# Reordering ScalarE's work in a recurrence step: early normalisation, late magnitudes, shorter GpSimd scales, paired bias matmuls

### What is the reference?

```python
xn  = layernorm(x)                                  # x: (4, 2048, 512)
xh  = xn @ w_in + b_in                              # 512 -> 1024
gate_x, gate_a = sigmoid(bdl(xh, w_gx)), sigmoid(bdl(xh, w_ga))
log_a = -8.0 * gate_a * softplus(a_real_param)
a   = exp(complex(log_a, a_imag_param * gate_a))    # magnitude and angle
xc  = gate_x * complex(xh[..., :512], xh[..., 512:])
xc  = sqrt(max(1 - exp(2 * log_a), 1e-6)) * xc
h_t = a_t * h_(t-1) + xc_t                          # along the sequence
y   = concat(h.real, h.imag) @ w_out + b_out
x1  = x + layernorm(y)
# second half: x1 + layernorm((shared FFN + two routed experts) / 2)
```

### Which lines change?

Magnitudes move from the head of ScalarE's step to behind the statistics of x. The fourth square of y and the normalisation of x move ahead of the evacuation. The copy of the high halves moves ahead of the exponentials of the same gate pair. The scale and epsilon of each variance move from GpSimd to ScalarE, so that GpSimd keeps one power for each scale (and for x one product). The bias matmul of even groups comes last and that of odd groups first, so that two bias matmuls stand next to each other.

```diff
             def scale_x(t):
-                pool.wait_ge(x_squares, G * (t - 1))
+                pool.wait_ge(x_vars, t - 1)
                 pool.wait_ge(xn_done, G * t)
                 after_wait(pool)
-                pool.tensor_scalar(x_sc[:, 0], x_ss[:], 1.0 / D, EPS, ALU.mult, ALU.add).then_inc(x_small, 1)
-                pool.wait_ge(x_small, 3 * t + 3)
-                pool.tensor_tensor(x_sc[:, 0], x_sc[:, 0], neg_half[:], ALU.pow).then_inc(x_small, 1)
+                pool.tensor_tensor(x_sc[:, 0], x_ve[:], neg_half[:], ALU.pow).then_inc(x_small, 1)
...
             def scale_y(t):
-                pool.wait_ge(y_stats, G * (t + 1))
+                pool.wait_ge(y_vars, t + 1)
...
-                pool.tensor_scalar(y_sc[:, 0], y_ss[:], 1.0 / D, EPS, ALU.mult, ALU.add).then_inc(y_small, 1)
-                pool.wait_ge(y_small, t + 1)
-                pool.tensor_tensor(y_sc[:, 0], y_sc[:, 0], neg_half[:], ALU.pow).then_inc(y_scaled, 1)
+                pool.tensor_tensor(y_sc[:, 0], y_ve[:], neg_half[:], ALU.pow).then_inc(y_scaled, 1)
...
                     bank = out_bank(t, j)
-                    pe.matmul(bank, ones_row[:], bout[:], start=True, stop=False)
+                    bias_first = j % 2 == 1
+                    if bias_first:
+                        pe.matmul(bank, ones_row[:], bout[:], start=True, stop=False)
                     for k in range(HC):
...
+                    if not bias_first:
+                        mm = pe.matmul(bank, ones_row[:], bout[:], start=False, stop=True)
                     mm.then_inc(out_done, 1)
...
                     act.activation(xn[:, j], x_in[:, j], ACT.Square, bias=x_neg[:, j:j + 1],
                                    accum_out=x_ss[:, j:j + 1]).then_inc(x_squares, 1)
+                act.wait_ge(x_squares, G * (t - 1))
+                act.activation(x_ve[:], x_ss[:], ACT.Identity, bias=eps[:, 0:1],
+                               scale=1.0 / D).then_inc(x_vars, 1)
...
+                    if r == TRANSPOSES_AFTER and not last(t):
+                        xt_high(t + 1, range(G))
                     if n % 2 == 1:
                         exps(t, n // 2)
-                    if r == TRANSPOSES_AFTER and not last(t):
-                        xt_high(t + 1, range(G))
...
                     act.activation(tanh_x[:, j], out_bank(t, j), ACT.Square,
                                    accum_out=y_ss[:, j:j + 1]).then_inc(y_stats, 1)
+                    if j == G - 1 and not last(t):
+                        act.wait_ge(y_stats, G * (t + 1))
+                        wait(act, y_scaled, t)
+                        act.activation(y_ve[:], y_ss[:], ACT.Identity, bias=eps[:, 0:1],
+                                       scale=1.0 / D).then_inc(y_vars, 1)
...
             def step(t):
-                mags(t)
                 norm_roots(t)
                 sines(t)
                 if not (isinstance(t, int) and t >= NT - 2):
                     x_statistics(t + 2)
+                mags(t)
                 if not first(t):
-                    y_squares(t - 1, range(3))
-                if not last(t):
-                    evacuate(t + 1, slice(0, SPLIT_AT))
-                if not first(t):
-                    y_squares(t - 1, (3,))
+                    y_squares(t - 1)
                 if not (isinstance(t, int) and t >= NT - 2):
                     normalise(t + 2)
                 if not last(t):
-                    evacuate(t + 1, slice(SPLIT_AT, None))
+                    evacuate(t + 1, slice(None))
```

More of the change, by code:

```diff
@@ L176, in phase_a @@
         halfpi = sb("halfpi", [P, 1])
+        eps = sb("eps", [P, 1])
+        x_ve = sb("x_ve", [P, G])
+        y_ve = sb("y_ve", [P, G])
         keep = sb("keep", [P, NT + 1])
@@ L207, in phase_a @@
         x_squares = sem("x_squares")
+        x_vars = sem("x_vars")
+        y_vars = sem("y_vars")
         x_bn_done = sem("x_bn_done")
@@ L259, in phase_a @@
         TRANSPOSES_AFTER = 13
-        SPLIT_AT = 4
         PARTS = (slice(0, 2), slice(2, 4))
@@ L374, in scale_x @@
             def scale_x(t):
-                pool.wait_ge(x_squares, G * (t - 1))
+                pool.wait_ge(x_vars, t - 1)
                 pool.wait_ge(xn_done, G * t)
                 after_wait(pool)
-                pool.tensor_scalar(x_sc[:, 0], x_ss[:], 1.0 / D, EPS, ALU.mult, ALU.add).then_inc(x_small, 1)
-                pool.wait_ge(x_small, 3 * t + 3)
-                pool.tensor_tensor(x_sc[:, 0], x_sc[:, 0], neg_half[:], ALU.pow).then_inc(x_small, 1)
-                pool.wait_ge(x_small, 3 * t + 4)
+                pool.tensor_tensor(x_sc[:, 0], x_ve[:], neg_half[:], ALU.pow).then_inc(x_small, 1)
+                pool.wait_ge(x_small, 2 * t + 5)
                 pool.tensor_tensor(x_sc[:, 1], x_neg[:], x_sc[:, 0], ALU.mult).then_inc(x_small, 1)
             def scale_y(t):
-                pool.wait_ge(y_stats, G * (t + 1))
+                pool.wait_ge(y_vars, t + 1)
                 wait(pool, x1_ready, G * t)
                 after_wait(pool)
-                pool.tensor_scalar(y_sc[:, 0], y_ss[:], 1.0 / D, EPS, ALU.mult, ALU.add).then_inc(y_small, 1)
-                pool.wait_ge(y_small, t + 1)
-                pool.tensor_tensor(y_sc[:, 0], y_sc[:, 0], neg_half[:], ALU.pow).then_inc(y_scaled, 1)
+                pool.tensor_tensor(y_sc[:, 0], y_ve[:], neg_half[:], ALU.pow).then_inc(y_scaled, 1)
             scale_first_x(0)
@@ L482, in out_project @@
                         mm = pe.matmul(bank, h[:, k // KC, k % KC, j * P:(j + 1) * P], wout[:, k],
-                                       start=False, stop=(k == HC - 1))
+                                       start=(k == 0 and not bias_first), stop=(k == HC - 1 and bias_first))
+                    if not bias_first:
+                        mm = pe.matmul(bank, ones_row[:], bout[:], start=False, stop=True)
                     mm.then_inc(out_done, 1)
@@ L498, in step @@
                     pe.wait_ge(wout_centered, HC)
-                    pe.wait_ge(dve_consts, 5)
+                    pe.wait_ge(dve_consts, 6)
             step(0)
@@ L528, in normalise @@
                     else:
-                        act.wait_ge(x_small, 3 * t + 5)
+                        act.wait_ge(x_small, 2 * t + 6)
                         act.wait_ge(x_squares, G * (t - 1))
@@ L560, in x_statistics @@
                 act.wait_ge(xn_done, G * t)
-                act.wait_ge(x_small, 3 * t + 2)
+                act.wait_ge(x_small, 2 * t + 4)
                 for j in range(G):
@@ L647, in _ @@
             act.activation(bout_hi[:], bout_raw[:], ACT.Copy).then_inc(act_small, 1)
-            act.wait_ge(dve_consts, 4)
+            act.wait_ge(dve_consts, 5)
             evacuate(0, slice(None))
             def step(t):
-                mags(t)
                 norm_roots(t)
@@ L714, in _ @@
             dve.memset(halfpi[:], math.pi / 2).then_inc(dve_consts, 1)
+            dve.memset(eps[:], EPS).then_inc(dve_consts, 1)
             dve.memset(carry[:], 0.0).then_inc(carry_done, 1)
@@ L1135, in _ @@
             pool.tensor_scalar(y_sc[:, 0], shared.y_ss[:], 1.0 / D, EPS, ALU.mult, ALU.add).then_inc(shared.y_small, 1)
-            pool.wait_ge(shared.y_small, NT)
+            pool.wait_ge(shared.y_small, 1)
             pool.tensor_tensor(y_sc[:, 0], y_sc[:, 0], neg_half[:], ALU.pow).then_inc(shared.y_scaled, 1)
```

### What did one profiled run look like?

How to read it: one execution, slowest core, us unless ns; L and a number is a source line. 1 busy time by engine, 2 the same in 40 slices (tenths; PEclk the granted TensorE clock), 3 DMA queues, 4 the chain that set the end, 5 groups by cost and what they waited for, 6 DMA issues and landing times.

```text
span 2898.8 us, 31001 instructions
## 1 busy us (share of the span) xinstructions
PE 2763.1 (95%) x11136; PEld 2059.2 (71%) x11136; DVE 1456.9 (50%) x1528; ACT 1286.6 (44%) x1983; POOL 287.9 (10%) x475
## 2 busy tenths in 40 slices
PE   6799999999999959999999999999999999999998
PEld 5355555555555527888888887888887888888887
DVE  5989999899899964322222222223223233223222
ACT  6867787877778714322222223223223133133122
POOL 0111111111111010100100100101001001001000
PEclk9899999999999979999999999999999999999999
DMA  3011111111121114100100010010010011010000
GB/s 125 15 44 43 63 67 43 43 43 43 43 78 38 59 44 145 44 15 30 44 15 30 20 39 31 1 59 30 1 59 31 0 55 33 1 51 28 10 15 15
DMA packets 57876, 115.65 MB, mean 40 GB/s; under 512 B 3946, under 2 KB 4080, under 8 KB 57492
## 3 DMA queue, kind: packets, MB, share of 16 engines
q1 hardware_dynamic: 57748, 113.96, 11.4%
HBM read 80.40 MB, written 33.55 MB: 39 GB/s over the span
## 4 chain that ended last, share of the span: by engine, by line
PE 61%; issue 0%; DVE 0%; POOL 0%; ACT 0%; POOLq 0%; DVEq 0%; ACTq 0%
PE psum L1163 12%; PE psum L1164 12%; PE psum L1165 12%; PE psum L1217 8%; PE psum L1215 8%; PE psum L1216 8%; PE psum L1157 1%; PE psum L1214 1%; DVE rows L1413 0%; DVE w_lo L1365 0%; POOL y_sc L1107 0%; ACT psum L1314 0%; DVE brow L1392 0%; DVE y_bn L1398 0%; DVE rows L1405 0%
## 5 line engine op out<-in xcount | busy, mean ns | idle before, releaser
L482 PE MATMUL psum<-wout,h 128*128 128x512 f32 x1024 | 463.3, 606 | 0.0
L1381 DVE TENSOR_TENSOR hid_lo<-psum,hid_hi 128x512 fp32r<-128x512 f32 x256 | 176.9, 691 | 566.5 <-ACT hid_hi L1303 566.3
L1374 DVE SCALAR_TENSOR_TENSOR psum<-psum,b_s,xn 128x512 f32<-128x512 f32 x128 | 97.1, 759 | 683.4 <-PE psum L1165 683.4
L1163 PE MATMUL psum<-xt_hi,sw_hi 128*128 128x512 f32 x1024 | 398.3, 389 | 0.0
L1164 PE MATMUL psum<-xt_lo,sw_hi 128*128 128x512 f32 x1024 | 398.3, 389 | 0.0
L1165 PE MATMUL psum<-xt_hi,sw_lo 128*128 128x512 f32 x1024 | 398.3, 389 | 0.0
L482 PEld LDWEIGHTS psum<-wout,h 128*128 128x128 f32 x1024 | 199.5, 195 | 237.0 <-issue 234.3
L1303 ACT ACTIVATE hid_hi<-psum 128x512 fp32r<-128x512 f32 x256 | 153.2, 598 | 370.7 <-DVE psum L1374 359.8
L1277 ACT ACTIVATE xn<-psum,b_s 128x512 f32<-128x512 f32 x128 | 88.3, 690 | 413.4 <-PE psum L1165 413.2
L458 PE MATMUL psum<-xt_hi,w_hi 128*128 128x512 f32 x512 | 232.2, 454 | 8.8 <-DVE xt_lo L709 8.8
L1286 ACT ACTIVATE psum<-psum,b_r 128x512 f32<-128x512 f32 x128 | 84.6, 661 | 319.2 <-PE psum L1165 318.7
(11 more groups left out here) (157 smaller groups left out, 4679.4 us busy)
## 6 DMA issues: line engine op xcount, KB each, us to landing
rows<-in_x SPq DMA_DIRECT2D x32, 1024.0 KB, 5.5
stage<-in_w SPq DMA_DIRECT2D x72, 256.0 KB, 3.4
x_rows<-rows SPq DMA_DIRECT2D x16, 1024.0 KB, 4.3
rows<-x_rows SPq DMA_DIRECT2D x16, 1024.0 KB, 5.5
out_rows<-rows SPq DMA_DIRECT2D x16, 1024.0 KB, 4.2
stage<-in_sw SPq DMA_DIRECT2D x24, 256.0 KB, 4.0
h<-in_w_in SPq DMA_DIRECT2D x1, 2048.0 KB, 10.1
wout<-in_w_out SPq DMA_DIRECT2D x1, 2048.0 KB, 12.1
```

Source lines behind the costliest of these rows:

```text
L482: mm = pe.matmul(bank, h[:, k // KC, k % KC, j * P:(j + 1) * P], wout[:, k], start=False, stop=(k == HC - 1))
L1163: pe.matmul(bank, w_hi[:, kc, at], xt_hi[:, kc], start=(kc == 0), stop=False)
L1381: dve.tensor_tensor(hid_lo[:, k % 2], bank, hid_hi[:, k % 2].bitcast(F32), ALU.subtract).then_inc(hid_lo_done, 1)
```

### How long did it take before?

| what | value |
|---|---|
| median of three runs | 2897.81 us (2895.91 to 2898.72) |
| profiled execution, its own time | 2900.57 us |
| its span | 2898.8 us |
| TensorE busy over the span | 2763.1 us (95%) |
| VectorE busy | 1456.9 us (50%) |
| ScalarE busy | 1286.6 us (44%) |
| GpSimd busy | 287.9 us (10%) |
| mean granted clock | 0.985 |

### What was expected?

VectorE was taken to set the 62.5 us step, with TensorE binding after the change at some 58.9 us. Removed TensorE waits, 34 us, plus pairing, about 9 us, made 43 us, to 2855 us; range 2838 to 2880 us.

### Did it help?

The kernel now needs 1.6% less time.

The changed kernel took 2851.33 us (median of 4 runs, 2849.17 to 2851.67) beside 2896.86 us for the kernel before on the same chip: a ratio of 0.984, 95% interval 0.9828 to 0.9852, or 45.5 us less. The forecast was 2855 us, 2838 to 2880.

A forecast was written before the change was run, and what follows sets the result against it.

The forecast's parts named there:

- TensorE waits 3.0 us a step, and of 39 us some 34 go: Ahead of the output projection TensorE waits for VectorE to free banks, 38.7 us over 13 steps; 34 us counted as saved.
- the copy of the high halves ahead of the exponentials: On ScalarE, no longer late at the gates: the earlier copy covers VectorE's 1.6 us a step of waiting for high halves.
- VectorE sets the pace: In the recurrence's 62.5 us step VectorE is busy for all but about 5.2 us; its step falls to about 57.7 us.
- its four waits: VectorE's waits for GpSimd's scale, high halves, sine and cosine: 4.3, 6.3, 4.1 and 6.2 us over four steps.
- VectorE's 1.1 us wait for the scale of y: VectorE's wait for GpSimd's residual scale, 1.1 us a step; after the change the scale comes well ahead of it.
- The magnitudes bring 2.6 us a step, for sine and cosine come sooner: ScalarE's 2.9 us of magnitudes move behind the cosine; most of VectorE's 2.6 us a step waiting for sine and cosine goes.
- the table load only moves: On ScalarE, the table load changes place only; the forecast gave it no saving.
- Pairing the bias matmuls saves about 9 us: In TensorE's output projection, pairing saves an estimated 0.5 to 0.7 us a step, about 9 us over 16 steps.

### Why was the prediction right on the time and wrong on the path?

The time forecast, 2855 us, is 4 us from the 2851.33 measured. The main cause is that ScalarE delivers the high halves of the next tile sooner, so that TensorE no longer waits 3 us a step for the banks: its waits for the low halves fell from 41.6 to 4.6 us, 37.0 of the 48.9 us by which the two profiled executions differ (the medians differ by 45.5). Most of the rest is TensorE's clock.

- **TensorE waits 3.0 us a step, and of 39 us some 34 go.** Held; 37.0 of 41.6 us went. Of the ways named to get there, the copy of the high halves ahead of the exponentials lay on the path: with it alone undone the kernel took 2865.47 us, 14 us more.
- **VectorE sets the pace; its four waits add up, and each one removed counts.** This step failed. The pace was a round of one step: output projection, fourth projection, then ScalarE without a gap to the high halves, low halves, output projection. VectorE stood in it with the low halves alone, and already waited 0.86 or 2.28 us for the high halves there; so its waits for sine and cosine, earlier in the step, were slack. With the squares and the normalisation alone moved, sine and cosine waits stayed at 1.02 and 1.54 us and TensorE waited 1.55 us; with the whole change but the high halves they were 0.34 us together and TensorE waited 1.56 us. Squares and normalisation, which were counted for VectorE's 1.1 us wait for the scale of y, brought 29.7 us when moved alone, for they left ScalarE's stretch.
- **The magnitudes bring 2.6 us a step, for sine and cosine come sooner.** The reason failed. The move is worth much (alone it took the kernel to 2867.34 us, 30.7 us less), but not by VectorE's waits. The step's third table load, 1.28 us, goes with the magnitudes out of ScalarE's gapless stretch to a place where ScalarE used to wait (6.03 us, up to 403.07): 1.4 us a step off TensorE's wait, 18.6 us in all, and the clock with it. That the table load only moves was said, and taken for nothing. In the changed kernel the load stands ahead of the magnitudes (1.28 us at 319.05) and none ahead of the tanh at 336.14 us.
- **Pairing the bias matmuls saves about 9 us.** This term is nothing: 2851.42 us with the pairing undone, 2898.14 us with it alone on the kernel before. The reading failed: 0.64 us from one start to the next was taken as the price of a bias matmul, while an output projection takes 28.07 us with single and 28.09 us with paired ones.
- **What was not in the sum**: TensorE's granted clock. Behind waits of 2.95 us it was 0.59 to 0.68 over the next 4 us in five of eleven steps, 1.7 us lost each time; behind the waits of 1.55 us with the magnitudes alone moved, and of 0.26 us in the changed kernel, it was 1.00. These five drops are 8.5 of the 9.9 us by which the output matmuls' busy time fell (463.3 to 453.4 us). By chance that is about what had been booked on the pairing, so the time forecast came out close by luck. The changed kernel with the high halves delayed by 2.5 us, which put TensorE's wait back to 2.51 us, took 2884.38 us and showed the drop in three of eleven such steps.
- **GpSimd's shorter scales** were not tried alone. That ScalarE waited 2.28 us for the old scale of x in the run with squares and normalisation alone, while TensorE's wait was set elsewhere, speaks for slack but does not show it.

The parts don't add: the magnitudes alone brought 30.7 us, squares and normalisation alone 29.7, everything but the high halves 32.7, and the whole change 45.5, each against the kernel before on its own chip. The first two shorten the same stretch until ScalarE is on time with TensorE's gates; then its last 8 us, from the fourth gate to the high halves, still make TensorE wait 1.55 us, and only copying ahead of the exponentials takes that away. The high halves alone were not tried.

### What carries over to other kernels?

When an engine already waits at the one place that feeds the bottleneck, its earlier waits may well be slack, as VectorE's 1.02 and 1.54 us for sine and cosine were here: follow the chain from the bottleneck's wait back until it closes on itself, and count only what lies on that round. Look on each round for a table load (1.28 us here) that could stand where its engine waits anyway. Price a matmul by a whole group with and without it (here 28.07 and 28.09 us), not by the distance of two starts (0.64 us).

### What did the runs show of the hardware?

- TensorE's granted clock over the next 4 us was lower behind some short waits: 0.61 behind one of 2.95 us (kernel before, 433.70), 0.68 behind one of 2.52 us (high halves delayed, 429.21), 0.66 behind the changed kernel's first one of 2.05 us, and 1.00 behind all eleven of 1.55 us (magnitudes alone). Not every wait of like length brought it: it was 1.00 behind those of 2.95 us at 371.50 and 497.60. In the kernel before, between 60 and 1000 us, each stretch of 2 us with a clock below 1.00 lies in a wait of TensorE (0.50 from 80 us on in the one of 18.00 us that ends at 92.93) or begins at most 4.2 us behind one. Which of the equal waits bring it stays open.
- A ScalarE table load cost the round 1.28 us plus about 0.1: the tanh behind it began 0.01 us after its end (kernel before, 415.21 + 1.28, 416.50), while without the load the tanh began 0.10 us ahead of the end of the normalisation (magnitudes alone, 400.18 + 2.92, 403.00).
